# Moving fills, first norms, expert combination and output stores across stage seams in an early-fusion transformer kernel

### What does this kernel compute?

```python
h = concat(image_embedding(x), text_embedding(x_txt))        # (4, 640, 192)
h = h + performer(layernorm(h))                              # layer 0
y = layernorm(h)
y = y + attention(layernorm(y, ln1))                         # softmax attention on the twice-normed rows
y = y + moe(layernorm(y, ln2))                               # sum of share_j * expert_j, j = 1, 2
h = h + y
h = h + delta_attention(layernorm(h))                        # layer 1: mixing paths, chunks, projection
h = h + top1_experts(layernorm(h))
```

### What does the change do?

Five edits. (1) In the operand stage the fills leave GpSimd: ScalarE writes the constant columns of `v`, and VectorE fills the rows of `stacks.k` at its end. (2) The moments, and the scales with their roots, of batch 0 for the operand stage and both routing stages are made in the stage ahead, while that works on later batches. (3) `h + x1` is summed on VectorE at the end of the first routing stage. (4) The `combine` block of the two-expert stage goes: the mixing stage loads the experts' rows into `part` (the memory of `x1`) and adds them, batches 0 and 1 around the first norm, 2 and 3 after the second. (5) The last `combine` and `store` become one block, in which each batch is stored when its sum is there.

```diff
+def first_moments(nc, own, f, src):
+    for s in range(TB):
+        own.count(nc.vector.bn_stats(f.stats[:, s, :], src[:, s, :]))
+    own.wait()
+    for s in range(TB):
+        own.count(nc.vector.bn_aggr(f.mv[:, s, :], f.stats[:, s, :]))
+    own.wait()
+    own.step(nc.vector.tensor_scalar(f.scale[:, 0, :], f.mv[:, :, 1], EPS, None, ALU.add))
+    own.step(nc.vector.reciprocal(f.scale[:, 0, :], f.scale[:, 0, :]))
+def first_twice(nc, own, f):
+    own.step(nc.vector.tensor_tensor(f.var[:, :], f.mv[:, :, 1], f.scale[:, 0, :], ALU.mult))
+    own.step(nc.vector.tensor_scalar(f.var[:, :], f.var[:, :], EPS, None, ALU.add))
+    own.step(nc.vector.reciprocal(f.var[:, :], f.var[:, :]))
+    own.step(nc.vector.tensor_tensor(f.scale[:, 1, :], f.var[:, :], f.scale[:, 0, :], ALU.mult))
...
 # performer, VectorE, then ScalarE
+                    if b == 1:
+                        ring.done()
+                        first_moments(nc, own, early, h[:, 0:TB, :])
+                        first_twice(nc, own, early)
+                        dve.sem_inc(early_ready, 1)
                     for s in range(TB):
                         src = ring.get()
                         ring.take(nc.vector.tensor_tensor(row(b, s), row(b, s), bank[:, src, 0:C], ALU.add))
...
+                    if b == 1:
+                        act.wait_ge(early_ready, 1)
+                        nc.scalar.activation(early.scale[:, :, :], early.scale[:, :, :], ACT.Sqrt)
...
 # attention_operands
-            @block.gpsimd
-            def _(pool):
-                nc.gpsimd.memset(v[:, :, :, :], 1.0).then_inc(set_up, 1)
-                pool.wait_ge(set_up, 1)
-                nc.gpsimd.memset(stacks.k[ROWS:ALL_ROWS, :, :], 1.0).then_inc(ones_ready, 1)
...
-                moments(0)
-                scales(0)
                 normed(0, 1)
                 normed(0, 0)
...
                     third(b, QK_EACH - 1)
+                nc.vector.memset(stacks.k[ROWS:ALL_ROWS, :, :], 1.0).then_inc(ones_ready, 1)
...
-                roots(0)
+                ones(0, TILES)
                 act.wait_ge(loaded, LOADED)
                 columns(0)
-                act.wait_ge(set_up, 1)
...
 # softmax_attention, VectorE (project_paths has the same after its batch 1)
+                    if m >= 0 and t == 4 and g == LOTS:
+                        ring.done()
+                        first_moments(nc, own, early, x1[:, 0:TB, :])
+                        dve.sem_inc(early_ready, 1)
...
 # route_tokens, VectorE
-                normalize(0)
+                first_normed()
                 normalize(1)
...
                 experts_by_slot()
+                if k == 2:
+                    for b in range(B):
+                        step.count(nc.vector.tensor_tensor(h[:, of(b), :], h[:, of(b), :], src[:, of(b), :], ALU.add))
...
 # mix_paths, SyncE, then VectorE
+                found_rows(0)
                 load(sp, pairs, loaded)
+                found_rows(1)
+                for b in range(2, B):
+                    sp.wait_ge(combined, b - 1)
+                    found_rows(b)
...
+                def combine(b):
+                    dve.wait_ge(found_in[b], 32)
+                    for j in range(2):
+                        for s in range(TB):
+                            t = b * TB + s
+                            own.count(nc.vector.scalar_tensor_tensor(h[:, t, :], found(b, j)[:, s, :], share[:, j, t:t + 1], h[:, t, :],
+                                                                     ALU.mult, ALU.add))
+                        own.wait()
+                    dve.sem_inc(combined, 1)
...
+                combine(0)
                 normalize(0)
+                combine(1)
                 dve.wait_ge(loaded, LOADED)
...
                 normalize(1)
+                combine(2)
+                combine(3)
                 dve.wait_ge(static_ready, 1)
...
 # the last block, in place of combine and store
+                for b in range(B):
+                    sp.dma_start(found[:, b, :, :], tokens[:, b, :, :]).then_inc(found_in[b], 16)
+                for b in range(B):
+                    sp.wait_ge(added, b + 1)
+                    sp.dma_start(rows[:, b * TB:(b + 1) * TB, :], h[:, b * TB:(b + 1) * TB, :]).then_inc(stored, 16)
```

More of the change, by code:

```diff
@@ L729, in norm_rows, with __init__ @@
         nc.vector.tensor_scalar(dst(s), src(s), z.mv[:, s, 0:1], z.rstd[:, s:s + 1], ALU.subtract, ALU.mult).then_inc(z.xn_ready, 1)
+class First:
+    def __init__(self, m):
+        self.stats = m.sbuf("first_stats", [P, TB, 6])
+        self.mv = m.sbuf("first_mv", [P, TB, 2])
+        self.scale = m.sbuf("first_scale", [P, 2, TB])
+        self.var = m.sbuf("first_var", [P, TB])
+def first_moments(nc, own, f, src):
[12 more added lines that the diff above has]
+    own.step(nc.vector.tensor_tensor(f.scale[:, 1, :], f.var[:, :], f.scale[:, 0, :], ALU.mult))
 def following(b):
@@ L816, in __init__, with performer @@
         self.pairs = ((self.w, io["perf_w"]), (self.wp, io["perf_wp"]), (self.feat, io["perf_feat"]))
-def performer(nc, h, perf_w, ident):
+def performer(nc, h, perf_w, early, ident):
     with Memory(nc, "perf") as m:
@@ L834, in performer @@
         banks = (3, 4, 5, 6, 7)
-        (set_up, filled, taken, aT_psum, aT_ready, dve_own) = m.sems(
-            *"set_up filled taken aT_psum aT_ready dve_own".split())
+        (set_up, filled, taken, aT_psum, aT_ready, dve_own, early_ready) = m.sems(
+            *"set_up filled taken aT_psum aT_ready dve_own early_ready".split())
         def of_three(slot):
@@ L1134, in normed @@
                     if which == 1:
-                        dve.wait_ge(root_ready, b + 1)
                         if b >= 1:
+                            dve.wait_ge(root_ready, b)
                             dve.wait_ge(turned, b)
+                    means, factors = (mv, scale) if b else (early.mv, early.scale)
                     for s in range(TB):
                         dst = xn[:, s, :] if which == 1 else x1[:, b * TB + s, :]
-                        ins = nc.vector.tensor_scalar(dst, h[:, b * TB + s, :], mv[:, s, 0:1], scale[:, which, s:s + 1], ALU.subtract, ALU.mult)
+                        ins = nc.vector.tensor_scalar(dst, h[:, b * TB + s, :], means[:, s, 0:1], factors[:, which, s:s + 1], ALU.subtract, ALU.mult)
                         if which == 1:
@@ L1179, in roots @@
                 def roots(b):
-                    act.wait_ge(scale_ready, b + 1)
+                    act.wait_ge(scale_ready, b)
                     nc.scalar.activation(scale[:, :, :], scale[:, :, :], ACT.Sqrt).then_inc(root_ready, 1)
@@ L1202, in values, with ones @@
                                              ACT.Copy).then_inc(value_taken, 1)
-                roots(0)
+                def ones(t0, t1):
+                    beyond = v[:, t0:t1, :, :].rearrange("p t h c -> p (t h) c")[:, :, D:]
+                    nc.scalar.activation(beyond, ident[:, 0:1].unsqueeze(2).to_broadcast([P, (t1 - t0) * H, VC - D]), ACT.Copy,
+                                         scale=0.0, bias=1.0).then_inc(set_up, 1)
+                ones(0, TILES)
                 act.wait_ge(loaded, LOADED)
                 columns(0)
-                act.wait_ge(set_up, 1)
                 for b in range(B):
@@ L1309, in top_counts, with softmax_attention @@
     return at
-def softmax_attention(nc, x1, v, stacks, qk_rows, ident, io):
+def softmax_attention(nc, x1, early, v, stacks, qk_rows, ident, io):
     exp_at, top_at = exp_counts(), top_counts()
@@ L1337, in softmax_attention @@
         (loaded, set_up, top_filled, top_taken, exp_filled, exp_taken, times_v_done, sums_ready, sums_used, placed_ready, attn_ready,
-         dve_own) = m.sems(
+         dve_own, early_ready) = m.sems(
             *("loaded set_up top_filled top_taken exp_filled exp_taken times_v_done sums_ready sums_used placed_ready attn_ready "
-              "dve_own").split())
+              "dve_own early_ready").split())
         def four(slot):
@@ L1459, in _ @@
                 transposed(B - 1)
+                act.wait_ge(early_ready, 1)
+                nc.scalar.activation(early.scale[:, 0, :], early.scale[:, 0, :], ACT.Sqrt)
             @block.tensor
@@ L1590, in slots_for, with route_tokens @@
     return n + n % 2
-def route_tokens(nc, name, k, src, share, table, x_rows, weights, weights_in, ident, ln, vectors, io):
+def route_tokens(nc, name, k, h, src, early, share, table, x_rows, weights, weights_in, ident, ln, vectors, io):
     slots = slots_for(k)
@@ L1694, in normalize, with first_normed @@
                     norm_rows(nc, dve, own, z, lambda s: src[:, b * TB + s, :], b, lambda s: xn[:, 0, b * TB + s, 0:C])
+                def first_normed():
+                    dve.sem_inc(z.var_ready, 1)
+                    for s in range(TB):
+                        nc.vector.tensor_scalar(xn[:, 0, s, 0:C], src[:, s, :], early.mv[:, s, 0:1], early.scale[:, 0, s:s + 1],
```

(65 more changed lines are left out.)

4 lines of the change are left out of this document (2 added, 2 removed).

### Where does the old version spend its time?

One profiled execution on the slowest core, in us unless ns is written; L12 is line 12 of the kernel. 1 busy time (PEld: TensorE's weight loads), 2 busy tenths in 40 slices (PEclk: granted clock), 3 DMA queues, 4 the chain that ended last, 5 costly groups with the idle time before them and its releaser, 6 DMA issues. The chain is left out here.

```text
span 2223.7 us, 49221 instructions
## 1 busy us (share of the span) xinstructions
PE 1772.2 (80%) x19300; PEld 1381.5 (62%) x19301; DVE 1277.5 (57%) x2844; ACT 922.1 (41%) x1928; POOL 443.5 (20%) x428
## 2 busy tenths in 40 slices
PE   8999975657699777999985499956885569965895
PEld 8999941312488644444444399954665569954894
DVE  6564549779555656877837222234877465546232
ACT  6565546457000043777762133324452324411342
POOL 0000007629100100000004322230001445503121
PEclk9999987969899977999995699987886555575898
DMA  4110000000000023212208111132120320006113
GB/s 164 49 27 19 10 14 0 1 0 0 1 1 1 9 68 95 37 37 48 43 1 297 53 52 50 51 97 43 18 35 2 88 55 0 1 31 246 44 50 95
DMA packets 115093, 107.46 MB, mean 48 GB/s; under 512 B 53091, under 2 KB 104352, under 8 KB 114338
## 3 DMA queue, kind: packets, MB, share of 16 engines
q1 hardware_dynamic: 107970, 92.18, 15.1%
q0 software_dynamic: 6720, 13.80, 1.8%
q10 hardware_dynamic: 288, 0.00, 0.0%
HBM read 78.78 MB, written 34.67 MB: 51 GB/s over the span
## 5 line engine op out<-in xcount | busy, mean ns | idle before, releaser
L374 PE MATMUL img_out<-img_w,img_feat 128*128 128x192 f32 x1728 | 283.7, 328 | 12.5 <-ACT img_feat L352 9.2
L374 PEld LDWEIGHTS img_out<-img_w,img_feat 128*128 128x128 f32 x1728 | 283.1, 192 | 12.4 <-ACT img_feat L352 8.8
L1368 DVE TENSOR_REDUCE att_peak<-att_bank 128x1 f32<-128x512 f32 x240 | 153.1, 684 | 39.5 <-PE att_bank L1475 38.0
L1422 ACT ACTIVATE att_probs<-att_bank 128x512 f32<-128x512 f32 x240 | 132.0, 611 | 70.8 <-PE att_bank L1487 70.6
L297 DVE SCALAR_TENSOR_TENSOR img_rest<-img_x,img_back,img_whole 128x1024 f32<-128x1024 f32 x60 | 77.0, 1284 | 118.6 <-ACT img_whole L339 118.6
L1475 PE MATMUL att_bank<-values_k,values_q 96*128 96x512 bf16 x480 | 123.8, 324 | 8.3 <-DVEq L1361 6.4
L666 PE MATMUL txt_bank<-txt_read,all_ident 128*128 128x512 f32 x192 | 98.0, 627 | 28.5 <-POOL txt_read L463 28.5
L1487 PE MATMUL att_bank<-values_q,values_k 99*128 99x512 bf16 x480 | 113.9, 303 | 1.9 <-ACT att_probs L1422 1.0
L463 POOL TENSOR_TENSOR txt_read<-txt_state,txt_c_row 128x1536 f32<-128x1536 f32 x32 | 110.0, 3439 | 4.8 <-DVE txt_state L545 4.8
L545 DVE TENSOR_TENSOR_SCAN txt_state<-txt_decay,txt_bank 128x1536 f32<-128x1536 f32 x32 | 107.3, 3353 | 6.0 <-ACT txt_bank L616 4.9
L2040 PE MATMUL moe_slots_bank<-moe_w,moe_slots_hT 128*128 x576 | 101.8, 327 | 0.7 <-DVE moe_slots_y L1976 0.7
(11 more groups left out here) (466 smaller groups left out, 4134.4 us busy)
## 6 DMA issues: line engine op xcount, KB each, us to landing
moe_w<-in_moe_w SPq DMA_DIRECT2D x16, 576.0 KB
ffn_w<-in_ffn_w SPq DMA_DIRECT2D x16, 576.0 KB
qk_rows<-qk_parts SPq DMA_DIRECT2D x8, 720.0 KB, 6.0
values_q<-qk_rows SPq DMA_DIRECT2D x72, 80.0 KB, 2.7
values_k<-qk_rows SPq DMA_DIRECT2D x72, 80.0 KB, 3.0
img_x<-in_x SPq DMA_DIRECT2D x20, 256.0 KB, 2.9
moe_x_rows<-in_moe_blank SPq DMA_DIRECT2D x1, 4632.0 KB, 17.0
moe_slots_x<-moe_x_rows SPq DMA_DIRECT2D x48, 96.5 KB, 1.9
```

The source lines that it names most:

```text
L374: ins = nc.tensor.matmul(out[:, t, 0:C], feat[:, g % RING, part, t * P:(t + 1) * P], w[:, k, :], start=(k == 0), stop=(k == KTILES - 1))
L1368: ring.take(nc.vector.tensor_reduce(peak[:, j, s, 0:1], bank[:, slot, :], AX.X, ALU.max))
L1422: ring.take(nc.scalar.activation(probs[:, m % KEEP, j, 0:UNIT], bank[:, slot, :], ACT.Exp, scale=float(D) ** -0.5))
```

### How long did it take before?

| | us |
|---|---|
| median of 3 runs (2223.6 to 2230.7) | 2226.29 |
| the profiled execution's own time | 2225.47 |
| its span in the profile | 2223.7 |
| TensorE matmuls busy (80%) | 1772.2 |
| VectorE busy (57%) | 1277.5 |
| ScalarE busy (41%) | 922.1 |
| GpSimd busy (20%) | 443.5 |

### Faster or slower?

Change in run time: -1.5%.

| | before | after |
|---|---|---|
| median, us | 2228.49 (4 runs, 2223.6 to 2237.09) | 2193.99 (4 runs, 2192.27 to 2201.15) |
| ratio of the times, 95% interval | | 0.9853 (0.9835 to 0.9872) |
| the profiled execution's own time, us | 2225.47 | 2192.27 |
| its span, us | 2223.7 | 2190.5 |
| mean granted TensorE clock | 0.839 | 0.846 |

The account below looks back on a forecast made before the run. No single engine bounds the kernel; a short serial chain at the seams between stages does, with TensorE idle. Net 11, 3, 7 and 3.5 to 4 us sum to 25: 2226 less 25 gives 2201 us, range 2186 to 2214.

Parts of the forecast that it names:

- Operand stage: Start of the operand stage: rows start near 767.6, 13.7 us go, 2.5 charged in the performer stage; net 11 us.
- Fills free of charge on the other engines: Operand stage: ScalarE's fill runs while TensorE transposes, VectorE's comes last in its stage; both charged nothing.
- Routing norms: Both routing stages: each loses 2.95 us, its forerunner gains some 2.3 of VectorE, partly hidden; 1.5 net each, 3 in all.
- Added sums hidden behind the scatters: End of the first routing stage: the added sums should hide behind the scatters.
- Combination, 12.6 us less: From combination start to the mixing norm's first row: 24.5 us become 11.9, so 12.6 go; net 7 after the charge.
- The combination of batches 2 and 3 in the mixing stage: Mixing stage: 7 us of VectorE added where it is the busiest engine; 5.5 us charged.
- Tail: Kernel end: three store issues of 0.86 us less and one stage boundary of at least 0.79 us; 3.5 to 4 us.
- The rival, a lower clock: TensorE's mean granted clock could fall from 0.839 to 0.825, 30 us, time near 2231 us; chance of slower 0.04.
- The bounds: Whole kernel: about 2188 us if moved work hides entirely, about 2212 if none does and the added sums show too.

### Why was the prediction right, and where it was off?

The change made the kernel 32.8 us faster (28.5 to 36.8); 25 had been forecast, 2201 us against 2193.99 measured. **The main cause is that two seams lost their idle time:** the operand stage became 12.4 us shorter, and the way from the experts to the first rows of the mixing stage 12.4 us shorter, each the mean over traces with the new code against those with the old. Put into the old kernel alone, the moved fills brought 11.8 us (6.9 to 16.7) and the moved combination 18.0 (13.1 to 23.0). Forecast and stages side by side show that no large errors cancelled: operand stage with its cost in the performer 11 and 10.4 us, routing norms 3 and 2.6, tail 3.5 to 4 and 4.8, and the combination 7 and 11.0, where the forecast was too low.

- **Operand stage, forecast 13.7 us less with 2.5 given back in the performer stage: right.** TensorE's first transpose moved from 15.4 to 1.6 us into the stage, and the performer grew by 2.0. The prediction said the chain was stretched by GpSimd's fills, and that was shown: with only the fills moved the transpose came at 5.2 us and the kernel took 2217.6; with only the norm moved, the fills staying, it came at 14.1 us and the kernel took 2226.21, 2.0 us less with an interval that holds zero. Under the fills five normalised-row operations took 13.99 us instead of 1.54. The Trainium skill, "SBUF — State Buffer", section "Who interferes with whom", says that a VectorE operation in a two-port mode and a GpSimd operation exclude each other for the whole length of whichever came first. The trace agrees, with additions of 0.17 us stretched to 4.57 and 6.10 that end with a fill; that they ran in such a mode is not shown here.
- **Fills free of charge on the other engines: nearly right.** ScalarE's 3.40 us lies beside the transposes. VectorE's 6.46 us outlasts the last copy of the stage and costs some 0.7 us at its boundary: from the issue of the stage's last store to the next stage's first load it took 8.0 us, 7.3 before.
- **Routing norms, 3 us net in all: right in sum, 2.6 by the stages, but unevenly spread.** The softmax and projection stages, which now make these norms, show no cost that can be measured (+0.1 and −0.9, less than they vary from trace to trace). The last routing stage lost 1.5, the first only 0.3, because of the next point.
- **Added sums hidden behind the scatters: wrong, by about 1 us.** The sums slowed two of the scatters behind which they were to hide, from 0.97 to 1.31 and 1.83 us of issue. The first routing stage took 81.5 us with only the norm moved and 84.1 with the sums added and the combination moved but the norm left (83.0 with neither).
- **Combination, 12.6 us less: right.** 11.75 us from load to first normalised row, 11.9 forecast. The forecast took the multiply-adds at 1.74 us for five; in the old kernel the first five had taken 4.63 beside 8.80 us of sums on GpSimd, so moving those sums to VectorE in another stage is likely part of the gain; no run moves them alone.
- **The combination of batches 2 and 3 in the mixing stage, 5.5 us charged for 7 us of VectorE: the mis-sized step.** VectorE was taken for the limit as the busiest engine of the stage. It was not: of 187.3 us, matmuls were busy for 145.3 and VectorE for 137.2. And in batch 1 it stood idle for 4.88 us waiting for ScalarE's root, and the added 7.16 us went mostly into that wait: the root came 2.0 us later, and the stage grew by 1.4 us on the mean. Without that work the wait was back, at 4.72 us; done twice, the second 7.1 us cost 7.0 at this place and the kernel took 2208.26. By whole times alone the charge is not settled: the kernel without the work took 2194.91 beside 2193.99, and by the ratios 4 us less, with intervals of ±4 us. Its mixing stage was 3.6 us shorter in one trace each; 1.7 of these are 24 products at a granted clock of 1.00 instead of 0.70, and 0.70 was also granted there in a kernel with the old stage.
- **Tail, 3.5 to 4 us: slightly low.** It gave 4.8 us: one stage boundary went, and three of the four stores are issued while the sums still run.
- **The rival, a lower clock: did not come.** The mean granted clock was 0.839 before and 0.846 after, though TensorE idled less.
- **The bounds, 2188 with all moved work hidden and 2212 with none: not quite the sum of its terms.** 13.7, twice 2.95, 12.6 and 3.5 to 4 us give 2190. With none hidden they give about 2205, so 2212 prices the added sums at 7 us, without a working; they cost about 1.

By stages 28.8 us are found; what is left to 32.8 lies inside the interval. The two traces alone would put another 7.6 us to the chunk and projection stages (280.8 to 273.2 us). That is not the change's: three kernels in which these stages are as they were took 273.5 to 275.2. Open stays why the moved combination alone measured 18.0 us (13.1 to 23.0) where its stages show 10.3. That the four parts alone add up to 41.8 the intervals allow.

### What carries over to other kernels?

Where a stage starts late, look at instructions that take many times their usual time, and at what ends together with them: here 13 us of GpSimd fills held a chain of 3.5, and moving the chain without the fills gained next to nothing. Before charging moved work in full to a busy engine, look for a wait on that engine behind the place where the work lands: here 4.9 us of slack swallowed most of 7.2, and the next 7.1 cost in full. Do not read a gain from one stage of two single traces: look at the same stage in kernels that do not change it.

### What was not expected of the hardware?

VectorE's sums of two tiles in SBUF slowed GpSimd's issue of scatters: 1.31 and 1.83 us beside 0.97 and 0.98 next to them, and 1.31 and 1.84 in the kernel with the sums and the combination alone. In kernels without the sums the longest such issue took 1.46, so the 1.83 lies outside what is otherwise seen; 1.31 is long only beside its neighbours. The Trainium skill, "SBUF — State Buffer", section "Who interferes with whom", says that such a sum competes with GpSimd's reads and infers that issuing descriptors is not held by it; these issues were stretched, and the measurement decides. Each of them also reads its row numbers from a tile in SBUF, so whether it was that read or the issue itself that was held, no run here separates.

The unchanged projection stage took 40.3 to 44.5 us in different executions, at granted clocks from 0.86 down to 0.73. In the mixing stage the same 24 products of batch 1 took 4.17 us at a granted clock of 1.00, 5.85 at 0.70 and 7.29 at 0.55, in three kernels in which that stage is the old one.
